# Loading the projection's first 16 groups of rows, and taking the statistics of its first 8, during the mixing before it

### Which function is being tuned?

```
x = x + 0.5 * ffn(layernorm(x))          # first block
x = x + attn(layernorm(x))               # layernorm, projection, scan
x = x + 0.5 * ffn(layernorm(x))          # the first block's program again

ffn(x):   logits = rmsnorm(x) @ [W_res, W_pre, W_post].T + base
          H_res = sinkhorn(50 iterations), H_pre, H_post = softmax
          x_pre = sum over the streams of H_pre * x ;  y = x_pre @ W_branch (512x512)
          out = ((1-g) I + g H_res) @ streams of x + H_post * y
attn(x):  xp = x @ x_proj_w.T  (96 columns: dt_in 64, B 16, C 16)
          dt = softplus(dt_in @ dt_proj_w.T + b);  h_t = exp(dt*A) h_{t-1} + dt*B*x
          y = sum over the states of C*h + D*x
```

### Which lines change?

One buffer of 16 group slots and one set of statistics buffers are now shared by the first ffn and the projection. While the ffn mixes its second half, SP loads the projection's group n into slot n as soon as the mixing has read that slot and group n has been stored. VectorE, which has ended the ffn's own work by then, takes the statistics of groups 0 to 7 inside the ffn's program; their two powers stand in GpSimd's program ahead of the last steps of the mixing and behind them. The projection starts with groups 0 to 15 loaded or under way and with the first 8 groups' statistics; its VectorE begins with the second block, its GpSimd with the third power. The wait of TensorE for the projection's weights moves from its start to its first product. Buffers that the scan keeps across programs and the ffn's two stored groups of `mixed_rows` share one region `spare`.

```diff
-def load_groups(sp, s, rows, src):
+def load_first_groups(sp, s, mixing, rows, src):
     for h in range(2):
         sp.sem_inc(s["loaded"][h], 16)
+    for n in range(2 * G):
+        h = n % 2
+        sp.wait_ge(mixing["rows_read"], GH + n + 1)
+        sp.wait_ge(mixing["stored"][h], 16 + (n // 2 + 1) * 16 * Q)
+        sp.wait_ge(s["loaded"][h], (n // 2 + 1) * 16)
+        sp.dma_start(rows[:, n * Q:(n + 1) * Q, :], rows_of(src, n)).then_inc(s["loaded"][h], 16)
+
+def load_other_groups(sp, s, rows, src):
     def load(n, h):
...
-    with sp.Fori(0, G, 1) as i:
-        for h in range(2):
-            load(i * 2 + h, h)
     with sp.Fori(G, BLOCKS * G // 2, 1) as i:
         for h in range(2):
             sp.wait_ge(s["tp_full"], (i * 2 + h - 2 * G + 1) * KB)
             load(i * 2 + h, h)
...
@@ ffn_program, SP, at its end
+            if following:
+                load_first_groups(sp, following[0], s, xh, dst)
@@ ffn_program, GpSimd
-                with pool.Fori(begin // 2, end // 2 - 1, 1) as i:
+                with pool.Fori(begin // 2, end // 2 - 2, 1) as i:
                     for h in range(2):
                         build_pre(i * 2 + h + 2, h, half)
                         build_mix(i * 2 + h, h)
+                if following and half == 1:
+                    pool_roots(nc, pool, following[1], following[0], 0, const[:, C_HALF:C_HALF + 8])
+                for h in range(2):
+                    build_pre(end - 2 + h, h, half)
+                    build_mix(end - 4 + h, h)
                 build_mix(end - 2, 0)
                 build_mix(end - 1, 1)
+            if following:
+                pool_roots(nc, pool, following[1], following[0], 1, const[:, C_HALF:C_HALF + 8])
@@ ffn_program, VectorE, at its end
             weights_of(1)
+            if following:
+                first_block_statistics(nc, dve, following[1], following[0], xh)
@@ project_program
-            load_groups(sp, s, xh, src)
+            load_other_groups(sp, s, xh, src)
...
-            with pool.Fori(0, CALLS, 1) as call:
-                pool_roots(nc, pool, m, s, call)
+            with pool.Fori(2, CALLS, 1) as call:
+                pool_roots(nc, pool, st, s, call, const[:, C_HALF:C_HALF + 8])
...
-            dve.wait_ge(s["const"], 16)
-            first_block_statistics(nc, dve, m, s, xh)
             with dve.Fori(1, BLOCKS, 1) as b:
-                row_statistics(nc, dve, m, s, xh, b)
+                row_statistics(nc, dve, st, s, xh, b)
...
             pe.wait_ge(s["const"], 16)
-            pe.wait_ge(s["weights"], 16)
             def project_part(c, part):
                 if part == 0:
+                    pe.wait_ge(s["weights"], 16)
@@ build
+        spare = Memory(nc, ctx, "spare").sb("spare", [P, SPARE])
+        with ExitStack() as carried:
+            m = Memory(nc, carried, "carried")
+            rows = m.sb("rows", [P, GH * Q, W])
+            statistics_buffers(m)
+            ffn_program(nc, "ffn1", ..., spare, rows, (project, m))
+            f = ScanInputs(spare)
+            project_program(nc, "project", ..., rows, m)
+        scan_program(nc, "scan", scan, x1, normed, projected, x2, f)
```

More of the change, by code:

```diff
@@ L50 @@
 CPB = SEQ // T
+C_CHAN = S + 1
+LANES = P // 2
+NB = T // P
+SPARE = P + CHUNKS // 2 + LANES + 2 * NB * S + 2 * T + DT * P + DT * C_CHAN + 2 * T
 LN_EPS = 1e-5
@@ L243, in first_block_statistics, with pool_roots @@
         row_statistics(nc, e, m, s, rows, 0, half)
-def pool_roots(nc, e, m, s, call):
+def pool_roots(nc, e, m, s, call, minus_half):
     e.wait_ge(s["ve"], call + 1)
-    nc.gpsimd.tensor_tensor(m.pow1[:, :], m.ve[:, :], m.minus_half, ALU.pow).then_inc(s["pow"], 1)
+    nc.gpsimd.tensor_tensor(m.pow1[:, :], m.ve[:, :], minus_half, ALU.pow).then_inc(s["pow"], 1)
 def wait_for_row(e, s, n, early):
@@ L332, in token_rows, with ffn_program @@
                     m.tokx[:, k * RT:(k + 1) * RT, :].rearrange("p t j -> p (t j)")).then_inc(s["row"], 1)
-def ffn_program(nc, tag, s, src, dst, consts, w_logit, base, gate, w_branch):
+def ffn_program(nc, tag, s, src, dst, consts, w_logit, base, gate, w_branch, spare, xh, following=None):
     with ExitStack() as ctx:
@@ L355, in ffn_program @@
         quad_mask = const[:, C_QUAD:C_QUAD + Q]
-        xh = m.sb("xh", [P, GH * Q, W])
         ring = m.sb("ring", [P, RING * Q, W])
         xT = ring[:, :, :].rearrange("p (c a) (b t) -> p c (a b) t", c=2, t=2 * GT)
-        mixed_rows = m.sb("mixed_rows", [P, 2 * Q, W])
-        token_buffers(m, mixed_rows[:, :, :])
+        mixed_rows = spare[:, 0:2 * Q * W].rearrange("p (a w) -> p a w", w=W)
+        token_buffers(m, mixed_rows)
         wl = m.sb("wl", [P, DT, NLP])
@@ L1016, with __init__, take @@
 class ScanInputs:
[L1019 to L1027, removed]
+    def __init__(self, spare):
+        first = 0
+        def take(n, rows=P):
+            nonlocal first
+            first += n
+            return spare[0:rows, first - n:first]
+        self.ident = take(P)
+        self.keep = take(CHUNKS // 2)
+        self.lane_mask = take(LANES)
+        self.b_time = take(2 * NB * S).rearrange("p (h a n) -> p h a n", h=2, a=NB)
+        self.dt_in = take(2 * T, RANK + 1).rearrange("p (h t) -> p h t", h=2)
+        self.wdt = take(DT * P, RANK + 1).rearrange("p (d c) -> p d c", d=DT)
+        self.chan = take(DT * C_CHAN).rearrange("p (d n) -> p d n", d=DT)
+        self.xn = take(2 * T).rearrange("p (h t) -> p h t", h=2)
+        assert first == SPARE
 def load_decay_inputs(nc, sp, s, f, projected, c, par):
@@ L1039, in load_decay_inputs, with project_program @@
                              .rearrange("n p -> p n")).then_inc(s["b_time"], 16)
-def project_program(nc, tag, s, src, normed, projected, consts, w_proj, scan, f, channels, w_dt, keep):
+def project_program(nc, tag, s, src, normed, projected, consts, w_proj, scan, f, channels, w_dt, keep, xh, st):
     with ExitStack() as ctx:
@@ L1048, in project_program @@
         ident = const[:, C_IDENT:C_IDENT + P]
-        m.minus_half = const[:, C_HALF:C_HALF + 8]
-        statistics_buffers(m)
-        xh = m.sb("xh", [P, 2 * R, W])
         wp = m.sb("wp", [P, DT, NP])
@@ L1134, in normalise_group @@
                 for q in range(Q):
-                    normalise(nc, m, xh[:, bass.ds((n % (2 * G)) * Q + q, 1), :],
+                    normalise(nc, st, xh[:, bass.ds((n % (2 * G)) * Q + q, 1), :],
                               n * Q + q).then_inc(s["norm"], 1)
@@ L1179 @@
                    "zeroed", "bn", "stat", "ve", "pow", "row"]
-C_CHAN = S + 1
 COUPLES = S // 2
-LANES = P // 2
-NB = T // P
 HSLOTS = 8
@@ L1650, in build @@
         scan["c"] = [ctx.enter_context(nc.semaphore(f"scan_c{k}")) for k in range(S // C_PIECE)]
[L1651 to L1656, removed]
+        spare = Memory(nc, ctx, "spare").sb("spare", [P, SPARE])
[3 more added lines that the diff above has]
+            statistics_buffers(m)
+            ffn_program(nc, "ffn1", ffn1, x, x1, consts, w_logit, base, gate, w_branch, spare, rows, (project, m))
+            f = ScanInputs(spare)
+            project_program(nc, "project", project, x1, normed, projected, consts, w_proj, scan, f, channels, w_dt,
+                            keep, rows, m)
+        scan_program(nc, "scan", scan, x1, normed, projected, x2, f)
+        with ExitStack() as own:
+            rows = Memory(nc, own, "ffn2").sb("rows", [P, GH * Q, W])
+            ffn_program(nc, "ffn2", ffn2, x2, out, consts, w_logit, base, gate, w_branch, spare, rows)
 def constants():
```

### Where does the old version spend its time?

One profiled execution on the slowest core, in us unless ns is written; L12 is line 12 of the kernel. 1 busy time (PEld: TensorE's weight loads), 2 busy tenths in 40 slices (PEclk: granted clock), 3 DMA queues, 4 the chain that ended last, 5 costly groups with the idle time before them and its releaser, 6 DMA issues. The chain is left out here.

```text
span 4016.7 us, 101818 instructions
## 1 busy us (share of the span) xinstructions
PE 3519.9 (88%) x33256; PEld 2551.8 (64%) x33256; DVE 3357.6 (84%) x5317; ACT 2686.8 (67%) x5414; POOL 2671.0 (66%) x2449
## 2 busy tenths in 40 slices
PE   8358757989999999999999999999999999852778
PEld 6222224567777777777777777877777777740222
DVE  7969126089999999999999999999999999787850
ACT  5744347767767777777776777777677777555434
POOL 0011110069999999999998999999999999301111
PEclk9669879989999999999999999999999999875989
DMA  9137379643122113213212312211321111650735
GB/s 323 70 95 189 92 206 368 217 97 71 41 45 62 52 35 80 51 39 66 62 41 46 73 41 53 62 52 35 73 59 40 39 40 36 202 197 16 211 97 138
DMA packets 362402, 382.84 MB, mean 95 GB/s; under 512 B 80781, under 2 KB 212493, under 8 KB 361613
## 3 DMA queue, kind: packets, MB, share of 16 engines
q1 hardware_dynamic: 238494, 237.80, 20.6%
q10 hardware_dynamic: 123440, 138.96, 12.3%
HBM read 240.91 MB, written 135.79 MB: 94 GB/s over the span
## 5 line engine op out<-in xcount | busy, mean ns | idle before, releaser
L1538 POOL TENSOR_TENSOR scan_ch<-scan_hs,scan_c_bc 128x512 f32<-128x512 f32 x2048 | 2531.1, 1282 | 202.5 <-DMA scan_c_bc<-projected 116.2
L1499 DVE TENSOR_TENSOR_SCAN scan_hs<-scan_decay,scan_h_last,scan_bx 128x512 f32<-128x512 f32 x2048 | 2439.3, 1258 | 36.4 <-PE scan_bx L1581 32.9
L1362 ACT ACTIVATE scan_decay<-scan_neg_dt,scan_a_pos 128x512 f32<-128x512 f32 x2048 | 1405.5, 711 | 0.2 <-DVE scan_hs L1499 0.2
L1581 PE MATMUL scan_bx<-scan_b_diag,scan_u_time 64*128 64x128 f32 x16384 | 1200.3, 286 | 25.7 <-DVE scan_hs L1499 20.2
L1607 PE MATMUL scan_acc<-scan_ident,scan_ch 128*128 128x128 f32 x8192 | 1193.6, 282 | 18.0 <-POOL scan_ch L1538 9.3
L1581 PEld LDWEIGHTS scan_bx<-scan_b_diag,scan_u_time 64*128 64x128 f32 x16384 | 1004.4, 189 | 291.0 <-DVE scan_hs L1499 155.1
L1607 PEld LDWEIGHTS scan_acc<-scan_ident,scan_ch 128*128 128x128 f32 x8192 | 886.2, 141 | 261.0 <-POOL scan_ch L1538 93.1
L459 POOL TENSOR_TENSOR ffn_mixed_rows<-ffn_mixed_rows,ffn_const 128x16 f32<-128x16 f32 x4 | 11.6, 2896 | 451.1 <-DVE ffn_mixed_rows L308 451.1
L1332 ACT ACTIVATE scan_ln1p<-scan_work 128x512 f32<-128x512 f32 x128 | 76.8, 600 | 314.0 <-PE scan_work L1558 314.0
L469 POOL TENSOR_TENSOR ffn_pre_blk<-ffn_const,ffn_ms 128x128 f32<-128x128 f32 x64 | 26.5, 417 | 349.7 <-PE ffn_xp L577 263.7
L593 PE MATMUL ffn_yp<-ffn_wb,ffn_xpT 128*128 128x512 f32 x512 | 250.1, 634 | 0.0
(11 more groups left out here) (187 smaller groups left out, 3594.1 us busy)
## 6 DMA issues: line engine op xcount, KB each, us to landing
ffn_xh<-x_dram SPq DMA_DIRECT2D x32, 1024.0 KB, 6.1
x<-ffn_mixed_rows ACTq DMA_DIRECT2D x128, 256.0 KB, 3.9
project_xh<-x SPq DMA_DIRECT2D x32, 1024.0 KB, 8.0
normed<-project_xT ACTq DMA_DIRECT2D x8, 4096.0 KB, 20.0
scan_xn<-normed SPq DMA_DIRECT2D x128, 256.0 KB, 2.8
scan_x_blk<-x SPq DMA_DIRECT2D x128, 256.0 KB, 2.7
x<-scan_o_sb ACTq DMA_DIRECT2D x128, 256.0 KB, 2.2
ffn_xh<-x SPq DMA_DIRECT2D x32, 1024.0 KB, 6.4
```

The source lines that it names most:

```text
L1362: A.activation(decay[:, n % RSLOTS, :], neg_dt[:, j % 2, :], ACT.Exp, scale=a_pos[:, j % DT, n:n + 1]).then_inc(s["decay"], 1)
L1499: V.tensor_tensor_scan(hs[:, n % HSLOTS, :], decay[:, n % RSLOTS, :], bx[n // 2 % 2][:, n % 2::2], h_last[:, j % DT, n:n + 1], ALU.mult, A ...
L1538: POOL.tensor_tensor(ch[:, n % GSLOTS, :], hs[:, n % HSLOTS, :], c_bc[:, par, n, :], ALU.mult).then_inc(s["scaled"], 1)
L1581: mm = PE.matmul(bx[p % 2][:, first:first + P], u_time[rows, j % 2, a, :], b_diag[rows, par, p, a, :, :].rearrange("p t e -> p (t e)"), st ...
```

### How long did it take before?

| what | before |
| --- | --- |
| median of 3 runs | 4017.57 us |
| the profiled execution's own time | 4018.54 us |
| its span in the trace | 4016.7 us |
| mean granted TensorE clock | 0.933 |
| busy PE / DVE / ACT / POOL | 88% / 84% / 67% / 66% |
| projection's row loads (`project_xh<-x`) | 32 of 1024 KB, 8.0 us from issue to landing |
| projection's stores (`normed<-project_xT`) | 8 of 4096 KB, 20.0 us |
| row loads issued | 565.7 to 694.1 us |
| row statistics | 573.8 to 706.9 us, 676 ns each, x128 |
| normalisations | 591.3 to 777.1 us, 812 ns each, x128 |
| transposes | 594.4 to 785.9 us, x512 |

### Faster or slower?

The kernel now needs 0.8% less time.

| | before | after |
| --- | --- | --- |
| first comparison, median | 4020.03 us (4 runs) | 3982.14 us (3975.12 to 3992.22, 4 runs) |
| ratio to before | | 0.992, 95% interval 0.9893 to 0.9947 |
| the profiled execution: own time, span | 4018.54, 4016.7 us | 3992.22, 3990.4 us |
| mean granted TensorE clock | 0.933 | 0.939 |

The kernel is faster by 37.9 us by these medians; the ratio of 0.992 stands for 32 us, and its interval allows 21 to 43 us. The profiled execution is the slowest of its four, and its span is 26.3 us shorter than that of before.

The account below looks back on a forecast made before the run. The prediction took the kernel, where the change acts, to wait first on loads and statistics, then to run at TensorE's pace. Sum: 4017.6 - 25 - 10 + 4 = about 3987 us, range 3974 to 4003 us.

Parts of the forecast that it names:

- The head shrinks by about 25 us: Projection's start: first normalisation at about 566.5 us, some 25 us earlier, as loads, statistics and chain move under the mixing.
- The rest of the projection gains 10 us: Projection after the first wait: some 10 of TensorE's 29 us idle time go, with fewer competing loads and no late statistics.
- The mixing pays 4 us: Second half's mixing and its last stores: 4 us longer, as 1 MB loads beside the stores double the traffic.
- The strongest rival: Second half's mixing: loads slow it to the first half's pace, up to 45 us more, near 4028 us; no separate chance.
- TensorE's work and its clock ramp remain: Projection: TensorE's busy time of 184.3 us stays, and so does the clock ramp at its start.
- that this work sets the pace: Projection after the first normalisation: TensorE's busy time, 184.3 us, sets the pace.

### Why was the prediction right, and where terms of it were not?

The forecast was 3987 us (3974 to 4003), and the medians were 3982.1 and, repeated, 3985.4 us, with ratios to before of 0.992 and 0.993. **The main cause** of the gain is the projection's exposed head: from the block's start to the first normalisation it took 27.05 us before and 0.36 us after, 26.7 us less.

- **The head shrinks by about 25 us: right.** It was shown part by part. With the loads left early and the statistics put back, the head was 16.4 us and the kernel took 3995.9 us; with both put back and the shared buffers kept, it was 26.0 us and the kernel was again as before (ratio 0.9991, interval 0.9978 to 1.0005). So 9.6 us of the head were the first loads, and 16.0 us the 16 row statistics (9.6 us), the small chain and a power. The whole times fall in the same order (by the ratios 4, 19 and 28 to 32 us below the kernel before) and are too coarse to split the gain; the split is the trace's. Only the first groups count: with 8 groups loaded early rather than 16 the ratio was 0.9937 (0.992 to 0.9955), equal to the changed kernel's repeated 0.993.
- **The rest of the projection gains 10 us, as loads no longer compete with the 4 MB stores and statistics no longer come late: wrong.** This is the step that failed. From the first normalisation to the last PSUM copy it took 212.1 us before, 210.1 and 209.2 us in two profiles after, 211.9 us with 8 groups early, 207.4 us with the statistics put back, and 210.1 us with everything put back: 0 to 5 us less, and nothing that can be told apart from the control. Late statistics had cost ScalarE only 0.5 us behind the head, so there was next to nothing to gain from them. The loads that the change moved are those of the first 16 groups; the loads of the last 16 still meet the stores, with the DMA engines busy all the time from 600 to 640 us.

  The waits that I meant to shorten lie in ScalarE's own issue of DMAs: where it issues its small store of 192 KB while much of its own 4 MB store is still to be moved, that issue takes up to 6.4 us rather than 0.35. ScalarE copies nothing meanwhile (13.7 us of waits ahead of its PSUM copies before, 11.9 and 10.4 in the two profiles after, 10.6 with everything put back).

  The loads do lengthen this hold: in the profiles before and after, with row or other loads beside them the 4 MB stores took 17 to 27 us to land, and held issues ended 7.7 to 13.5 us after the 4 MB store's; with nothing beside them they took 12.7 and 13.2 us, and held issues ended 4.7 and 5.4 us after. But moving out half of the loads left others beside the stores, and the holds stayed.

  With either the large or the small stores on SP's queue the holds were gone, and this stretch took 194.0 and 194.2 us (16 us less, of which these waits account for 11.9). The kernels themselves were not faster (ratios 0.9936 and 0.9953), since the loads of the scan's inputs then came late: from the last PSUM copy to the first scan instruction it took 30.9 and 38.1 us in place of 14.4. The Trainium skill, "DMA: Bandwidth & Descriptors", section "Queues, rings and completion order", says that SP and ACT each own one row of rings on the same 16 engines and that descriptors are consumed in ring order. The runs fit this: the long issues followed the queue on which the 4 MB stores lay. On ScalarE's they held its small store; on SP's they held a load of the scan's inputs for 4.9 us, while ScalarE's small stores were issued in 0.32 to 0.35 us. What exactly blocks the issue no run here shows.
- **The mixing pays 4 us: too much.** From its first matmul to its last store's issue it took 135.0 us before and 135.9 us with everything put back; in the five kernels with 16 early loads it took 137.2, 134.8, 136.8, 136.4 and 134.3 us, mean 135.9. The means differ by 0 to 1 us, less than the 3 us by which these five differ among themselves, with the DMA engines up to 0.96 busy at 291 GB/s. The stores to the scratch tensor took 4.0 us to land (median, from 440 to 565 us) with the loads beside them, 3.8 us before. The Trainium skill, "DMA: Bandwidth & Descriptors", in the same section, says that each DMA engine takes turns between the queues that have work, packet by packet; the loads on SP's queue and the stores on ScalarE's fit that.
- **The strongest rival, the mixing at the pace of the ffn's first half, 4028 us: excluded.** From 460 to 540 us TensorE was busy for 18.4 to 19.1 us of each 20 with the loads beside it, 18.8 to 19.5 without, and the half took 134.3 to 137.2 us rather than 135.0. So loads alongside are not enough to slow the mixing to the first half's pace. What does was not tried; VectorE's own work is a candidate, 18.98 us of 20 in the first half and none in the second from 440 us on, before the change.
- **TensorE's work and its clock ramp remain: right; that this work sets the pace: only in part.** Over the whole stage its matmuls were busy for 114.9 + 72.4 = 187.3 us before and 117.8 + 70.7 = 188.5 us after (the forecast's 184.3 us ended at 800 us and left out seven of them). Its granted clock, after an idle stretch at 0.50 (1.2 GHz), was 0.60, 0.66 and 0.66 in the 10 us stretches from 590 us before, and 1.00 (2.4 GHz) from 620; after, it was 0.50, 0.53 and 0.83 from 570 us and 1.00 from 600. The 194.0 and 194.2 us without ScalarE's holds show that TensorE's work alone was not what made the stage last 210.
- **Sum.** The terms as measured are 26.7 + 2.0 - 2.2 = 26.5 us from the two profiles of the first comparison, where the forecast had 31. The missed 10 and the overstated 4 partly cancel, so that the total came so near is in part luck. The repeated comparison (30.2 us, interval 22 to 34) agrees with the traces' sum. The 37.9 us of the first one are medians of 4 runs each, and its interval (21 to 43) reaches down to it; the parts of the trace that the change doesn't touch varied between kernels by up to 10 us in the scan and by 5 us ahead of the mixing. Whether the shared buffers' placement adds a few microseconds stays open: its control allows between 9 us faster and 2 us slower.

### What carries over to other kernels?

At a boundary between stages, measure from the block's start to the first instruction of the bounding engine: that stretch is what prefetching gave here, once and no more (26.7 of 27.05 us), and one early block of data was enough for it. Moving half of a stage's loads out gave its rest next to nothing: its waits lay in an engine's own issue behind its own large store, and enough loads stayed beside the stores. Before counting on a gain from earlier statistics, read how long anyone waited for them (0.5 us here). Before moving a transfer to another queue, look at what that queue issues next: here 16 us won on ScalarE came back as 16 and 24 us of late inputs of the next stage.

### What did the runs show of the hardware beyond what I had expected?

- The issue of a 192 KB store took 0.32 to 0.37 us where nothing held it and 4.9, 5.3 and 6.4 us where it came 4.4 us behind a 4 MB store of the same engine that took 19 to 24 us to land; 4.4 us behind one that landed in 12.7 us it took 0.34 us. The engine does nothing else meanwhile.
- The mixing bore twice the traffic (142 to 291 GB/s, DMA share 0.60 to 0.96) without a loss that can be measured.
- VectorE's row statistics beside GpSimd's mask building slowed neither, by the means: 679 ns for a row from 440 to 560 us, as in the projection before, and 242 ns for a mask of 128x32 against 244 without the statistics.
